# Expert layers on one core: an earlier matmul to wait for in ScalarE's first quarter, and two weight halves moved on GpSimd

## The edit

ScalarE's copy of the first quarter of unit `u` waits for `u - 1` completed `down`s and no longer for `u`. ScalarE splits weight halves 10 and 11 after the gelus of unit 0 (12 and 13 after unit 2, 14 and 15 after unit 3), and GpSimd subtracts halves 10 and 11 after the last batch, between small powers for the layer norms. The halves before them are spread otherwise over the steps of the last batch.

```diff
@@ GpSimd, last batch and behind it
-                        split_lo(*{1: (0,), 2: (1, 2), 3: (3,), 4: (4, 5), 5: (6,), 6: (7, 8, 9), 7: (10, 11)}[p])
+                        split_lo(*{1: (0,), 2: (1, 2), 3: (3,), 4: (), 5: (4,), 6: (5, 6, 7), 7: (8, 9)}[p])
...
             gap(0)
-            for g in (1, 2):
-                for n in range(2):
-                    tail_power(g, n)
+            tail_power(1, 0)
+            split_lo(10)
+            tail_power(1, 1)
+            split_lo(11)
+            tail_power(2, 0)
+            tail_power(2, 1)
@@ ScalarE, last batch
-                        split_hi(*{1: (0, 1), 2: (2, 3), 3: (4,), 4: (5, 6), 5: (7, 8), 6: (9, 10), 7: (11,)}[p])
+                        split_hi(*{1: (0, 1), 2: (2,), 3: (3,), 4: (4, 5), 5: (6, 7), 6: (8,), 7: (9,)}[p])
@@ ScalarE, gelus
                     if f == 0 and u > 1:
-                        act.wait_ge(w2_done, u)
+                        act.wait_ge(w2_done, u - 1)
...
             for u in range(UNITS_E):
                 gelus(u)
-                if u == 1:
+                if u == 0:
+                    split_hi(10, 11)
+                elif u == 2:
                     split_hi(12, 13)
-                elif u == 2:
+                elif u == 3:
                     split_hi(14, 15)
                 elif u == 5:
                     input_transposed(1, Rb)
```

## What the kernel has to compute

```python
x = x + xattn(layernorm(x), ctx)          # q, k, v, softmax with a null key, Wout, layer norm
h = layernorm(x)
logits = h @ router_w.T + router_b
topk_vals, topk_idx = top_k(logits, 2);  topk_w = softmax(topk_vals)
for e in range(8):
    cw = sum(where(topk_idx == e, topk_w, 0))
    y = gelu(h @ w1[e].T + b1[e]) @ w2[e].T + b2[e]      # w1: 512 x 128, w2: 128 x 512
    out = out + y * cw[:, None]
x = x + layernorm(out + h)
```

## The kernel as it stood

| what | before |
|---|---|
| median of 3 runs, us | 360.47 (360.22 to 362.87) |
| profiled execution: its own time, its span, us | 359.41, 357.5 |
| TensorE matmul busy, us (share of the span) | 305.4 (85%) |
| VectorE busy | 230.9 (65%) |
| ScalarE busy | 222.3 (62%) |
| GpSimd busy | 116.4 (33%) |
| chain that ended last: TensorE, ScalarE, VectorE, issue, GpSimd | 61%, 14%, 10%, 8%, 5% |
| TensorE matmul busy from 128 to 181 us, and from 300 to 320 us | 52.49 of 53, 17.46 of 20 |
| granted clock of TensorE from 260 to 280 us, and from 300 to 320 us (1 is full) | 0.91, 1.00 |

### Its profile

How to read it: one execution, slowest core, us unless ns; L and a number is a source line. 1 busy time by engine, 2 the same in 40 slices (tenths; PEclk the granted TensorE clock), 3 DMA queues, 4 the chain that set the end, 5 groups by cost and what they waited for, 6 DMA issues and landing times.

```text
span 357.5 us, 5954 instructions
## 1 busy us (share of the span) xinstructions
PE 305.4 (85%) x1940; PEld 232.9 (65%) x1940; DVE 230.9 (65%) x581; ACT 222.3 (62%) x573; POOL 116.4 (33%) x215
## 2 busy tenths in 40 slices
PE   6699999999999999999968849885868588888862
PEld 6687877787778787787744738563655356555642
DVE  3996878665777477774488277278246635675566
ACT  3656778766778578775696457475326455666640
POOL 3877665342542334342769520001300000000001
PEclk9879999999999999999996998999889989999986
DMA  7803200000000000000022302111111002100010
GB/s 248 318 1 103 77 2 0 2 2 0 0 0 0 0 0 0 0 0 2 11 72 95 119 0 65 25 33 33 25 29 24 7 0 74 45 30 32 29 59 29
DMA packets 7763, 14.23 MB, mean 40 GB/s; under 512 B 944, under 2 KB 1968, under 8 KB 7744
## 3 DMA queue, kind: packets, MB, share of 16 engines
q1 hardware_dynamic: 7456, 13.67, 11.6%
q10 hardware_dynamic: 288, 0.32, 0.3%
HBM read 13.43 MB, written 0.56 MB: 39 GB/s over the span
## 4 chain that ended last, share of the span: by engine, by line
PE 61%; ACT 14%; DVE 10%; issue 8%; POOL 5%; DMA 1%; SPq 1%; DVEq 0%; POOLq 0%
PE Rb L601 16%; PE Tb L868 13%; ACT V L579 9%; PE Ob L654 8%; PE Tb L641 7%; PE S L601 6%; PE S L629 6%; POOL Pr L313 2%; DVE QK L930 2%; ACT QK L583 2%; ACT Pr L453 2%; DVE big L930 1%; PE Ob L601 1%; DMA V<-in_wq 1%; PE Tb L888 1%
## 5 line engine op out<-in xcount | busy, mean ns | idle before, releaser
L313 POOL TENSOR_SCALAR Pr<-Pr,rden 128x256 f32<-128x256 f32 x128 | 58.9, 479 | 88.4 <-DVE rden L1029 88.4
L930 DVE TENSOR_TENSOR QK<-V,QK 128x512 fp32r<-128x512 f32 x64 | 44.0, 692 | 56.0 <-ACT QK L583 55.9
L583 ACT ACTIVATE QK<-V 128x512 fp32r<-128x512 f32 x64 | 40.4, 632 | 54.9 <-PE Tb L868 53.3
L601 PE MATMUL S<-xn2T,big 128*128 128x512 f32 x192 | 58.9, 424 | 15.0 <-ACT V L579 15.0
L453 ACT ACTIVATE Pr<-S,nm 128x256 f32<-128x256 f32 x128 | 58.8, 480 | 0.0
L601 PEld LDWEIGHTS S<-xn2T,big 128*128 128x128 f32 x192 | 33.9, 194 | 36.9 <-ACT V L579 31.9
L868 PE MATMUL Tb<-QK,big 128*128 128x512 f32 x180 | 48.5, 423 | 0.0
L579 ACT ACTIVATE V<-S,cols_sb 128x512 f32<-128x512 f32 x64 | 42.9, 671 | 5.7 <-PE S L601 5.7
L359 POOL TENSOR_TENSOR rstd<-ve,mhalf 128x2 f32<-128x2 f32 (+1 forms) x9 | 8.0, 886 | 109.0 <-DVE ve L940 109.0
L868 PEld LDWEIGHTS Tb<-QK,big 128*128 128x128 f32 x180 | 36.7, 207 | 8.4
L1017 DVE TENSOR_REDUCE mx<-S 128x4 f32<-128x1024 f32 x32 | 39.1, 1223 | 2.2 <-PE S L629 0.8
(11 more groups left out here) (161 smaller groups left out, 416.3 us busy)
## 6 DMA issues: line engine op xcount, KB each, us to landing
Wraw<-in_w_t SPq DMA_DIRECT2D x16, 256.0 KB, 2.9
Pr<-cw_scratch SPq DMA_DIRECT2D x16, 256.0 KB, 3.1
Wraw<-in_wv SPq DMA_DIRECT2D x2, 512.0 KB, 8.1
PT<-in_wk SPq DMA_DIRECT2D x1, 768.0 KB, 6.4
acc<-in_wout SPq DMA_DIRECT2D x1, 512.0 KB, 9.3
V<-in_wq SPq DMA_DIRECT2D x1, 384.0 KB, 4.8
x_sb<-in_x SPq DMA_DIRECT2D x1, 384.0 KB, 6.7
yT<-in_ctx_t SPq DMA_DIRECT2D x1, 384.0 KB, 7.8
```

The costliest lines, as they stand in the source:

```text
L313: last = pool.tensor_scalar(Pr[:, p % 2, h, q, :], Pr[:, p % 2, h, q, :], rden[:, p % 4, h * QT + q:h * QT + q + 1], 1.0, ALU.mult, ALU.mult)
L583: act.activation(Hs[:, 0, (u % 2) * FC + f, :], Hf[:, f, :], ACT.Copy).then_inc(h_hi, 1)
L601: last = pe.matmul(dst, a, b_, start=n == 0, stop=n == len(steps) - 1)
L930: return dve.tensor_tensor(dst, full, hi.bitcast(F32), ALU.subtract)
```

## Expected

The prediction took a hand-over between TensorE and ScalarE to bound the expert stage. Savings of 23 us (rhythm) and 10 (pauses), minus 4 returned and zero for weight halves, sum to about 29: 331.5 us, range 324 to 342.

## Timing with the edit

Faster: a run takes 11.7% less time than it did.

| what | before | after |
|---|---|---|
| median, us | 360.35 (359.4 to 362.87, 4 runs) | 318.0 (317.36 to 319.19, 4 runs) |
| ratio to before | 1 | 0.8828, 95% interval 0.8777 to 0.8878 |
| profiled execution: its own time, its span, us | 359.41, 357.5 | 319.19, 317.2 |

The changed kernel is 42 us faster. The two profiled executions differ by 40.3 us in their spans, and it is this difference that the traces can account for.

A forecast was written before the change was run, and what follows sets the result against it.

The forecast's parts named there:

- 13 steps of the rhythm: Expert stage, from the fourth up at 228 us: 13 units fall from 7.48 to about 5.7 us, saving about 23 us.
- pauses ahead of some downs, and the slow downs behind them: Expert stage: VectorE's small chains start earlier, shortening pauses before some downs, which run at half speed; 10 us back.
- given back to VectorE and ScalarE: Expert stage: VectorE's regular work, norms and gates, and ScalarE's splits return some of the gain; minus 4 us.
- the last unit: End of the expert stage: the forecast gave it no term of its own, counting 13 units from the fourth up.
- the last attention batch and the first units: Moved weight halves relieve the last batch by at most 1 us, then lie in idle time; put at zero.
- The moved weight halves: Weight splits and subtractions on ScalarE and GpSimd: at most 1 us in the last batch, then idle time; zero.
- The other side: Expert stage: VectorE's low parts and norms hold each unit at 7.5 us, about 360 us; chance within 1% 0.03.

## Review

### Why the prediction had the cause right and the size too small

The cause is the one wait. A unit is one expert on 512 tokens: TensorE does an up, four quarters of the hidden layer, and a down, which sums them; ScalarE takes the gelu of each quarter and copies it for the down, and VectorE subtracts. Before, ScalarE's first copy of a unit stood behind the down of the unit just before it, though the slot that it writes had been read by the down of the unit before that. So ScalarE idled while TensorE did the down, and then TensorE's next up crept along behind ScalarE's gelus, one quarter each 1.24 us. With the wait alone changed the kernel took 318.75 us; the whole change took 318.0 and the kernel before 360.35. With all of the change but the wait it took 358.72.

The forecast was 331.5 us, 324 to 342, so the measured time lies 6 us under the range. Term by term, with what the two traces show (40.3 us in the spans):

| term of the forecast's sum | forecast, us | measured, us |
|---|---|---|
| 13 steps of the rhythm | 23 | 26.3 |
| pauses ahead of some downs, and the slow downs behind them | 10 | 8.9 |
| given back to VectorE and ScalarE | minus 4 | 0 |
| the last unit | not counted | 5.0 |
| the last attention batch and the first units | 0 | 0.2 |
| sum (of the terms before rounding) | 29 | 40.3 |

**The rhythm.** The forecast said that a unit would then be bound by TensorE at about 5.7 us instead of 7.48. The mechanism was right; a unit measured 5.44 us, and 20.00 of 20 us of TensorE were busy from 280 to 300 us. The size came from adding durations: a group of 12 matmuls lasts 2.88 us, but the next group starts 2.72 us after it, for the end of the last matmul overlaps the next group. Twice 2.72 is 5.44. The last six steps of the 13, which have no pause, were 12.12 us shorter in all, 2.02 us each; 13 of these make 26.3 us and not 23. The Trainium skill, "TensorE: Matmul & The Clock Gate", section "Back-to-back issue gap", puts an isolated 512-column matmul at about 216 ns in the fast clock state and, by its formula, 427 ns in the slow one. By the first figure 24 matmuls would take an estimated 5.2 us. At full granted clock this trace has 2.72 / 12 = 227 ns, a little more than that, and the measurement decides; for the slow state the measurement agrees, since with the wait alone changed one up took from 212.36 to 217.49 us, 428 ns a matmul, at a granted clock of 0.52. The same section of the Trainium skill has about 131 ns as the sustained figure for a stream of weight loads and matmuls, an estimated 3.1 us for 24; these ups and downs are such a stream, the trace does not agree, and its 227 ns decides.

**The pauses.** The forecast counted 10 us back, because VectorE's small chains for the second half's input and gates would start earlier. They measured 8.9 us, which is what is left of the 23.0 us between the downs of units 1 and 8 after seven steps of 2.02 us. That they hung on the same wait was shown by putting the old wait back in units 2 to 8: 340.95 us, 23.0 us more than the changed kernel, where the rhythm alone would be 14.1. The forecast called the downs behind the pauses half speed; the one of 4.59 us had a granted clock of 0.61 in the mean, so most of it and not all was at the lower level of 1.2 GHz.

**What VectorE and ScalarE would take back.** This step failed. The forecast took off 4 us for ScalarE's weight splits and for VectorE, which has 4.2 us of regular work a unit and the norms and gates on top. A unit of 5.44 us leaves room for that: with a further 128 x 512 subtraction in every unit the kernel took 318.64 us. ScalarE takes nothing back either: the ups' wait for its gelus, 15.0 us before, is 0.0 after. Where VectorE does hold TensorE (1.98 and 0.91 us, twice in all) this is in the term of the pauses: the three pauses and the slow downs behind them came to about 13 us before (8.3 us of pauses, 4.9 us over three downs of 2.88), and the forecast took back only 10. So what it took off once more, the 4 us, was not there.

**The last unit.** This is the step that was left out. ScalarE waited 14 times, the forecast counted 13 steps, and the fourteenth is the dearest: the last down has no up beside it, so all of ScalarE's and VectorE's chain of four quarters lay bare. With the old wait in the last unit alone the kernel took 324.56 us, and in its trace the end was 5.2 us longer than in the changed kernel's.

**The moved weight halves.** The forecast put them at zero. In the trace the first up of the expert stage starts 1.7 us earlier (203.70 against 205.40) and the down of unit 1 only 0.2 us earlier, as TensorE's wait for the gates (5.69 against 4.88 us) and an up at a lower clock (5.00 against 4.31 us) take it back. How much of the 1.7 us is the halves' is not shown: with the wait alone changed, and the halves not moved, the first up started at 203.83. Alone, with the old wait, the moved halves made the kernel 0.2 to 1.0% faster. Whether anything of that remains beside the new wait is open: with and without them the medians are 318.0 and 318.75 us, and the intervals overlap. The share of units 9 to 15 rests on two runs as well: with the old wait in all units and the halves moved the kernel took 358.72 us, with the old wait in units 2 to 8 only 340.95. These 17.8 us stand beside 12.1 and 5.0 us in the traces before and after.

**The other side.** The forecast's strongest counter-case was that VectorE would hold each unit at 7.5 us and the wait would only change its name. It did not come: VectorE's wait for ScalarE's copies fell from 55.9 to 14.6 us with the change, for it had been idle behind the same wait.

### What to carry to other kernels

With two buffers in turn, the writer of unit `u` has to wait for the readers of unit `u - 2`; a count that is one too high turns two engines that could overlap into two that alternate. To size what such a wait is worth, subtract start-to-start times of unbroken groups (not durations) from the present period, and price the last unit by itself: without a next unit to overlap, the whole chain of the other engines stands on the path. And do not take a loss off the sum for an engine whose work per unit fits into the new period, when the places where it does not fit are already in another term.

### What was not expected of the hardware

The same pause did not always cost TensorE its clock. Before the down of unit 4 TensorE stood still for 1.98 us both in the changed kernel and in the one with the wait alone changed, and did four short transposes. The first then granted a mean clock of 0.58 from 244 to 248 us and the down took 4.58 us; the second granted 1.00 and took 3.01. These are the two stretches, the changed kernel first (length, then busy us and instructions of PE, PEld, DVE, ACT, POOL, then granted clock, DMA share, GB/s; a clock of 1.00 is 2.4 GHz, 0.50 is 1.2 GHz):

```profile
240.00:244.00 4.00, 2.02 (x12) 1.42 (x10) 3.97 (x9) 3.85 (x7) 0.39 (x1) 1.00 0.18 60
244.00:248.00 4.00, 4.00 (x13) 3.19 (x12) 1.87 (x4) 1.82 (x4) 4.00 (x4) 0.58 0.01 5
```

```profile
240.00:244.00 4.00, 2.02 (x11) 1.44 (x11) 3.97 (x8) 3.91 (x7) 0.80 (x1) 1.00 0.19 66
244.00:248.00 4.00, 4.00 (x19) 3.26 (x19) 2.80 (x5) 1.92 (x4) 4.00 (x4) 1.00 0.00 0
```

The difference in that down, 1.57 us, is of the size of the spread between the runs of one kernel (317.36 to 319.19 us), so a single profiled execution cannot price a pause this short.
